# Two-layer decoder on eight cores: order of key copies, last scores and weight splits behind the compressed attention

## The edit

- TensorE does the first key product between the last group product and the last projection, and the other three behind the projection.
- ScalarE copies keys 0, 2 and 3, with the norm's logarithm and root (`ln_rstd(3)`) behind key 0 instead of behind key 2; VectorE copies key 1 between the norm's statistics and its normalising.
- The last scores (`score4(3)`) come ahead of the first weighted sum instead of behind it.
- The four parts of the network's weights are split in another order: down weights first, then gate and up. ScalarE's copies of the two down parts stand behind the query copies 1 and 2, those of gate and up at units 0 and 1 of the softmax; units 2 and 3 have none. GpSimd follows the same order.

```diff
-        f1_parts = ((f1g, ...), (f1u, ...), (f1d, ..., (slice(0, 5), slice(None))), (f1d, f1_tail[0:64], ...))
+        f1_parts = ((f1d, ..., (slice(0, 5), slice(None))), (f1d, f1_tail[0:64], ...), (f1g, ...), (f1u, ...))
 # GpSimd
-                if n < 2:
+                if n >= 2:
                     for k in range(KD):
                         g.tensor_tensor(lo[:, k], src[:, k], hi[:, k], ALU.subtract).then_inc(f1_cvt, 1)
-                elif n == 2:
+                elif n == 0:
 # TensorE
             group_product(NU - 1)
+            keys1(0)
             project(NU - 1)
-            for i in range(4):
+            for i in range(1, 4):
                 keys1(i)
 ...
             for u in range(1, NU):
                 turn_pairs(U4, u)
-                weigh_pairs(U4, 4, u - 1)
                 if u == 1:
                     score4(3)
+                weigh_pairs(U4, 4, u - 1)
 # ScalarE
-            for k in range(4):
+            for k in (0, 2, 3):
                 step_copy(kT1[:, 2 * k:2 * k + 2, :].rearrange("p h n -> p (h n)"), ("k1", k))
-                if k == 2:
+                if k == 0:
                     ln_rstd(3)
 ...
+            def ffn1_high(n):
+
+                if n == 0:
+                    act.wait_ge(f1_int, 5)
+                w, src, p, at = f1_parts[n]
+                act_(w[0][(p,) + at], src, ACT.Copy).then_inc(f1_hi, 1)
+
             for i in range(NP):
                 step_copy(qT[:, 2 * i:2 * i + 2, :].rearrange("p h n -> p (h n)"), ("q1", i))
+                if i in (1, 2):
+                    ffn1_high(i - 1)
 ...
             for u in range(NU):
                 if u >= 1:
                     turned_pairs(U4, u)
                 if u + 2 < NU:
                     exp_pairs(U4, u + 2)
-                ffn1_high(u)
+                    ffn1_high(u + 2)
 # VectorE
-            layer_norm(3)
+            def second_keys():
+                b = step_wait(("k1", 1))
+                v.tensor_copy(kT1[:, 2:4, :].rearrange("p h n -> p (h n)"), bank(b)).then_inc(step_free[b], 1)
+
+            layer_norm(3, beside=second_keys)
```

More of the change, by code:

```diff
@@ L220, in build @@
         f1_raw = [f1_f32[:, 1408 * j:1408 * (j + 1)].rearrange("p (k n) -> p k n", n=FF1N) for j in range(2)]
[L221 to L224, removed]
+        f1_parts = ((f1d, f1_f32[:, 2816:4096].rearrange("p (j n) -> p j n", n=D), slice(0, P), (slice(0, 5), slice(None))),
+                    (f1d, f1_tail[0:64], slice(0, 64), (5, slice(None))),
+                    (f1g, f1_raw[0], slice(0, P), (slice(None), slice(0, FF1N))),
+                    (f1u, f1_raw[1], slice(0, P), (slice(None), slice(0, FF1N))))
         h_hi, h_lo = (r[:, KD * CN:2 * KD * CN].rearrange("p (k n) -> p k n", k=2) for r in (HI, LO))
@@ L1164, in _ @@
                     turned_pairs(U4, 0)
[L1166 to L1171, removed]
             for u in range(NU):
```

## The computation

```python
# _L1_attn_ref ends
inter = jnp.einsum('btgf,gfi->btgi', ao, Wg)
return inter.reshape(b, t, G * INTER) @ Wo
# _L1_xattn_ref: 16 query heads, 8 key heads, keys from the context
q, k, v = text_hidden @ Wq, vision_tokens @ Wk, vision_tokens @ Wv
attn = softmax(where(mask, einsum('bhtd,bhsd->bhts', q, k) / scale, -inf))
out = einsum('bhts,bhsd->bhtd', attn, v) @ Wo
# _L1_ffn_ref: DIM = 256, HID = 704
W = (wq - 128.0) * scale[:, None]
return _qlinear(silu(_qlinear(x, wq_gate)) * _qlinear(x, wq_up), wq_down)
# the layer
x = _layernorm(x + _L1_attn_ref(x, ...))
x = _layernorm(x + _L1_xattn_ref(x, ctx_1024, ...))
x = _layernorm(x + _L1_ffn_ref(x, ...))
```

## The kernel as it stood

| | before |
|---|---|
| median of 3 runs | 262.49 us (261.79 to 276.89) |
| profiled execution, its own time | 263.42 us |
| span of its slowest core | 261.4 us |
| spans of the eight cores | 257.5 to 261.4 us |
| PE busy | 227.8 us (87%) |
| DVE busy | 140.1 us (54%) |
| ACT busy | 116.8 us (45%) |
| POOL busy | 51.4 us (20%) |

### One profiled run, no edit

The page is one execution under the profiler, slowest core; times in us unless marked ns, Lnnn a source line. Parts: engine busy times, 40 slices in busy tenths (PEclk is TensorE's granted clock), DMA queues, the critical chain, the costliest instruction groups (busy, mean ns, idle before and its releaser), DMA issues. The chain is left out here.

```text
span 261.4 us, 4475 instructions; the slowest of 8 cores (257.5 to 261.4 us)
## 1 busy us (share of the span) xinstructions
PE 227.8 (87%) x1831; PEld 165.2 (63%) x1831; DVE 140.1 (54%) x303; ACT 116.8 (45%) x216; POOL 51.4 (20%) x52
## 2 busy tenths in 40 slices
PE   2979897999999999999987685989998799977990
PEld 1534454668776665976755443768887598743980
DVE  1457579747677915564586349344523226635344
ACT  1022444344325616564474466167643434462450
POOL 1746082920000000000000000032511000388000
PEclk9999999999999999999999686599999999999997
DMA  6999910008998991000000004300000000000001
GB/s 187 262 345 324 342 42 4 0 0 262 286 321 271 286 298 53 0 1 3 3 3 0 3 0 181 153 1 0 3 0 0 0 3 0 3 4 0 0 0 40
DMA packets 3459, 24.05 MB, mean 92 GB/s; under 512 B 528, under 2 KB 1008, under 8 KB 2160
## 3 DMA queue, kind: packets, MB, share of 16 engines
q1 hardware_dynamic: 3440, 23.78, 28.3%
HBM read 23.50 MB, written 0.26 MB: 91 GB/s over the span
## 5 line engine op out<-in xcount | busy, mean ns | idle before, releaser
L910 ACT ACTIVATE S<-ps 128x512 f32<-128x512 f32 x37 | 21.9, 593 | 42.5 <-PE ps L424 13.0
L378 POOL TENSOR_TENSOR S_r<-S,S_r 128x1024 fp32r<-128x1024 f32 x4 | 9.5, 2365 | 134.0 <-ACT S_r L1145 134.0
L450 PE MATMUL ps<-S,VT 128*64 128x256 f32 x256 | 31.8, 387 | 2.4 <-DVE S L1219 1.5
L450 PEld LDWEIGHTS ps<-S,VT 128*64 128x64 f32 x256 | 17.0, 137 | 13.8 <-issue 4.0
L686 PE MATMUL ps<-HL_r,S_r 128*128 128x256 f32 x136 | 18.1, 283 | 1.7 <-DVE OT L1406 0.9
L686 PEld LDWEIGHTS ps<-HL_r,S_r 128*128 128x128 f32 x136 | 16.8, 188 | 2.5 <-issue 1.4
L525 PEld LDWEIGHTS ps<-S 128*64 128x64 f32 x384 | 14.7, 160 | 4.4 <-issue 4.4
L525 PE MATMUL ps<-S 128*64 128x64 f32 (+1 forms) x384 | 16.4, 250 | 0.1
L489 PE MATMUL ps<-first,S 128*128 128x256 f32 x64 | 15.0, 386 | 0.2 <-ACT first L914 0.2
L546 PE MATMUL ps<-S,PT 128*64 128x256 f32 x128 | 15.1, 384 | 0.0
L999 ACT ACTIVATE OT<-S 128x512 f32<-128x512 f32 x15 | 8.9, 623 | 12.8 <-DVE S L1373 12.8
(11 more groups left out here) (196 smaller groups left out, 443.2 us busy)
## 6 DMA issues: line engine op xcount, KB each, us to landing
S<-in_x_q SPq DMA_DIRECT2D x2, 2048.0 KB, 17.3
S<-in_x SPq DMA_DIRECT2D x1, 3072.0 KB, 12.8
S<-in_l_o SPq DMA_DIRECT2D x1, 3072.0 KB, 25.6
S<-in_x_o SPq DMA_DIRECT2D x2, 1024.0 KB, 17.2
S<-in_l_comp SPq DMA_DIRECT2D x1, 2048.0 KB, 14.5
S<-in_f SPq DMA_DIRECT2D x1, 2048.0 KB, 8.2
S<-in_x_k SPq DMA_DIRECT2D x2, 512.0 KB, 9.0
S<-in_x_v SPq DMA_DIRECT2D x1, 1024.0 KB, 12.8
```

Source lines behind the costliest of these rows:

```text
L378: g.tensor_tensor(x1q_lo[:, :, cut], x1q_w[:, :, cut], x1q_hi[:, :, cut].bitcast(F32), ALU.subtract).then_inc(q1_wlo, 1)
L450: last = mm(ps[64 * l:64 * l + 64, b, j * D:(j + 1) * D], x, o_w[:, 2 * p + l, :], start=True, stop=True, skip_group_check=True)
L910: act_(dst, bank(b), ACT.Copy).then_inc(step_free[b], 1)
```

## Expected

The prediction took TensorE to bound the changed stretch, full except in short gaps. Its two gains gave 262.49 - 1.1 - 0.7 = 260.7 us, range 259.7 to 262.0 us.

## Timing with the edit

The edit saved 1.1% of the run time.

| | before | after |
|---|---|---|
| median of 6 runs | 262.65 us (261.79 to 280.75) | 259.37 us (258.93 to 276.21) |
| ratio, 95% interval | 1 | 0.9889 (0.9865 to 0.9913) |
| profiled execution, its own time | 263.42 us | 259.32 us |
| span of its slowest core | 261.4 us (core 1) | 257.3 us (core 5) |
| spans of the eight cores | 257.5 to 261.4 us | 254.9 to 257.3 us |

A forecast was written before the change was run, and what follows sets the result against it.

The forecast's parts named there:

- Class: Whole kernel: within 2% of the time before, given 0.97; faster by over 2% 0.01, slower by over 2% 0.02.
- two gains: 1.1 us at the fourth norm and 0.7 us at the last softmax, each from shortening a gap in TensorE's work.
- The norm's gap: Fourth norm: logarithm behind one key copy, so VectorE normalises from about 203.85 instead of 204.96 us; gain 1.1 us.
- 0.15 us had been allowed for it: Fourth norm: the first key product, about 0.9 us, slides into TensorE's 0.7 us wait, starting the norm some 0.15 us later.
- neither the end of the keys nor the last key copies hold the transposes: After the fourth norm: keys end at about 204.0 us on TensorE, so they and the last two copies delay no transposes.
- The last softmax: Last score product moves ahead of the first weighted sum; last maximum and TensorE's awaited turn come 0.73 us sooner; gain 0.7 us.
- the forecast 1.9: Last softmax: the last score product would be ready about 1.9 us sooner, though VectorE had idled only 0.73 us.
- The early splits: GpSimd's weight splits, ending at 241.08 us before the network's products at 241.22, move earlier so that both gains survive.
- would have eaten both gains: Before the network: GpSimd's splits, left in their old place, would cancel the 1.1 and 0.7 us.
- waits of about 2 us: Beside the queries: ScalarE's copies of the down weights fit its idle waits of about 2 us.
- The strongest way to a slower time: Granted clock falls to 0.6 over two slices (13 us) of the later stretch, costing about 5 us: 266 us; slower by over 2%: 0.02.

## Review

### Why the prediction was right, and where it was not

The change made the kernel 1.1% faster (ratio 0.9889, interval 0.9865 to 0.9913; 262.65 to 259.37 us). The forecast was 260.7 us, in a range of 259.7 to 262.0 us, within 2%. Class and direction held, and the sign and place of two gains. The changed stretch alone would give 262.5 - 2.2 = 260.3 us, inside the range; the median lies 0.3 us below the range through a further 0.7 to 1.1 us that was not traced to the change.

The main cause is that three waits between the last copy of the compressed attention and the feed-forward network became shorter. That stretch took 42.77 us before and 40.57 us after, on every core within 0.06 us. Each part was run alone: the key and norm part 41.82 us, the last scores 42.02 us, the early splits 42.26 us (on seven of the eight cores). The savings 0.95, 0.75 and 0.5 us make the 2.20 us.

- **The norm's gap, forecast 1.1 us, measured 0.95 us.** The mechanism was right: VectorE had idled 1.97 us because ScalarE's logarithm stood behind three key copies, and afterwards the normalising follows the key copy without idling. The normalising even came 1.37 us sooner behind the last group copy (5.14 us instead of 6.51), where 1.11 were forecast: the first key product fitted whole into TensorE's wait and delayed nothing (VectorE's sum ahead of the norm starts 2.78 us behind the group copy in both), while 0.15 us had been allowed for it. Then 0.42 us were lost between the normalising and the first query product (2.38 us instead of 1.96). What failed was the step that neither the end of the keys nor the last key copies hold the transposes. The fourth key product waits until the copy that moved to VectorE, between statistics and normalising, has freed its PSUM bank: TensorE waited 0.70 us for it and the keys ended at 202.77 us, although the first normalised half was there at about 202.0 us. Two errors of opposite sign brought the sum near; that part is luck. A kernel with another bank for the fourth key product was not run.
- **The last softmax, forecast 0.73 us, measured 0.75 us.** Counted from the first query product the last scores came 1.51 us sooner (18.39 us instead of 19.90), not the forecast 1.9: they now start 0.1 us behind ScalarE's copy of the last queries, which the program makes them wait for. That cost nothing, since only VectorE's idle time of 0.73 us ahead of the last maximum could be gained. Reading the gain from the idle time of the engine that consumes, and not from the move, was right. It came in full with the score move alone (42.02 us).
- **The early splits, forecast 0 by themselves and a condition for the rest; measured 0.5 us by themselves and no condition.** The step that failed is that the splits, left in their old place, "would have eaten both gains". GpSimd's end, 0.14 us ahead of the network, was taken as a fixed time. It hangs on ScalarE's copies of the weights, and these hang on the softmax. With the late splits put back into the changed kernel the stretch was 41.07 us: 1.70 us of gain stayed, and GpSimd's end again lay 0.14 us ahead. The forecast also put ScalarE's copies of the down weights into waits of about 2 us. The long one (1.26 us) went into a wait of 0.82 us, and the third query copy came 0.26 us later behind the first query product (5.10 us instead of 4.84); it held nothing up.
- **What the splits did instead.** In their old place GpSimd was at work up to the network's start. VectorE's two normalising instructions took 1.24 us beside it, and 0.73 us where GpSimd was idle. The trace before showed this (1.24 us in the fifth norm, 0.73 us in the fourth) and the forecast did not compare them. Two chains then ended together: ScalarE's copy, late by the 0.5 us, and GpSimd's padding, both at 241.08 us before the change. The early splits shortened both. That slowed normalising passes on in full was shown by moving one subtraction of 0.72 us beside it: 0.26 us more on the pair and 0.26 us more on the stretch, with GpSimd long done. The padding alone beside it cost nothing (40.57 us). So the old place of the splits costs the 0.5 us, by both runs that changed only it; which of GpSimd's instructions make up the half that one subtraction does not explain stays open.
- **The clock.** The strongest way to a slower time was a fall of the granted clock between 200 us and the network. After the change the clock was granted in full there on all eight cores. But such a fall exists: with the early splits alone, one core of eight went to half the clock for about 3 us at the start of the queries, and that run of products took 6.33 us instead of 4.8. It cost that core 1.5 us, not the 5 us of the forecast, and not the time of the kernel, since another core was slower. It was seen once, in a kernel that keeps the old order at the norm; whether the new order makes it rarer is not shown.
- **The rest.** The other 0.7 to 1.1 us of the measured difference (2.9 us by the ratio, 3.3 us by the medians, less 2.20) was not traced to the change. The time is that of the slowest of eight cores, and in the profiled execution of before that core had a granted clock of 0.76 between 140 and 175 us, where the others had 0.80 to 0.90, and came 2.0 us later to the changed stretch than the slowest core after. Averaged over the eight cores it came 0.5 us later. That this is chance is likely and not shown. The stages ahead hold the same instructions. The changed kernel with only one subtraction moved, behind that point, had its slowest core arrive at 197.75 us instead of 196.47, and over the traces of seven undisturbed executions the latest core arrives between 196.2 and 198.45 us. The changed kernel with only GpSimd's padding moved measured 0.9931 (0.9877 to 0.9986) in another comparison, where 2.20 us would give 0.9916; that interval holds 0.9889 too. With the splits alone put back the time fell by 2.37 us where the stretch fell by 1.70, with the key and norm part alone by 0.42 where it fell by 0.95.

VectorE and GpSimd meet in SBUF by the Trainium skill, SBUF — State Buffer, section "Who interferes with whom": the two share a pair of ports, a VectorE instruction in a 2-port mode (`tensor_scalar` can enter one) and one with two SBUF inputs contend for it, and "the other fully blocks". The traces agree in so far as a `tensor_scalar` of VectorE is slowed beside GpSimd's subtraction. Whether it ran in a 2-port mode they do not show; alone it takes 0.41 us, about as much as VectorE's `tensor_tensor` of the same 128x256 (0.42 us). They do not agree on the block: beside 2.14 us of GpSimd's padding, which began 0.5 us sooner and reads SBUF too, the pair took 0.75 us.

### What to carry to other kernels

When an engine that looks idle enough ends just ahead of a join, follow what releases it before counting it as a bound: if its work waits for the chain that is being shortened, it moves along. Compare the duration of one instruction in all its places in the trace; the same form at 0.73 and at 1.24 us names a conflict that no wait shows. When a copy is moved to another engine, look also for who waits for the bank that it frees.

### What the runs showed of the hardware

- VectorE's `tensor_scalar` on 128x256 float32 in SBUF with two per-partition scalars: a pair takes 0.73 us alone, 0.75 us beside GpSimd's `tensor_scalar` (128x128), 1.00 us beside the last 0.53 us of GpSimd's two-operand subtraction (64x256), and 1.24 us where such a subtraction ended 0.27 us into it and the padding followed at once. Beside GpSimd's subtractions of 128x512 (235.13 to 238.32 us before), VectorE's sum of a PSUM and an SBUF operand took 0.69 us and its statistics pair 0.75 us, the same as without them.
- In the same execution of the same program the granted clock over 140 to 175 us was between 0.76 and 0.90 from core to core, and the core at 0.76 was 4.0 us behind the fastest at the end of the compressed attention; 0.7 us of that it had already at 143.9 us.
- A fall of the clock can hit one core alone: with the early splits alone, core 3 was at 0.50 of the full clock from 203 to 205 us and its 36 query products took 6.33 us instead of 4.8, while the other seven kept the full clock behind the same gaps. In the execution of before, cores 4 and 5 had 0.81 over 236 to 250 us, cores 6 and 7 of the same die 1.00.
